# Routing of eight batches inside attention: the merged heads share a bank with the maxima's rows, the routing steps move closer to their heads, and POOL works out six roots

**Profiler page.** The page is one execution under the profiler, slowest core; times in us unless marked ns, Lnnn a source line. Parts: engine busy times, 40 slices in busy tenths (PEclk is TensorE's granted clock), DMA queues, the critical chain, the costliest instruction groups (busy, mean ns, idle before and its releaser), DMA issues.

```text
span 688.9 us, 12080 instructions
## 1 busy us (share of the span) xinstructions
PE 482.5 (70%) x3519; PEld 368.4 (53%) x3519; DVE 384.4 (56%) x1235; ACT 221.6 (32%) x578; POOL 349.4 (51%) x476
## 2 busy tenths in 40 slices
PE   0741898888898430699989994157764499999960
PEld 0630344444443210688877783145553499999950
DVE  8981576788786460154444442689955044444426
ACT  0451065555667310333323331134431122222210
POOL 9394221115556673256545537014444867777730
PEclk9985599888899655799999998597765599999985
DMA  5089989746588697789999723961111799999927
GB/s 184 4 203 244 341 291 298 218 94 155 166 238 279 208 402 285 229 270 313 347 298 309 244 95 106 353 273 55 70 69 61 258 388 360 349 353 361 375 100 276
DMA packets 82915, 163.95 MB, mean 238 GB/s; under 512 B 13070, under 2 KB 58142, under 8 KB 81072
## 3 DMA queue, kind: packets, MB, share of 16 engines
q1 hardware_dynamic: 56832, 106.20, 46.3%
q0 software_dynamic: 13968, 32.29, 12.7%
q10 hardware_dynamic: 12064, 24.84, 12.4%
HBM read 104.94 MB, written 66.78 MB: 249 GB/s over the span
## 4 chain that ended last, share of the span: by engine, by line
PE 32%; DMA 13%; DVE 9%; issue 2%; POOL 2%; ACT 1%; SPq 1%; POOLq 0%; DVEq 0%
PE sc_ps L1790 11%; DMA hd_side<-held 6%; PE hd_ps_up L1246 6%; PE sc_ps L1772 5%; DMA rows<-hd_side_out,hd_side_target 3%; PE hd_ps_out L1252 2%; DMA sc_rows<-rows 2%; PE hd_ps_x L1224 2%; PE sc_ps L1780 1%; DVE sc_rows L1879 1%; PE sc_ps L1740 1%; POOL rows L1393 1%; PE sc_ps L1728 1%; DVE sc_n_stats L1473 1%; DMA listed<-sc_empty,sc_index 1%
## 5 line engine op out<-in xcount | busy, mean ns | idle before, releaser
L1021 DVE TENSOR_REDUCE at_top<-at_ps_top 128x2 f32<-128x512 f32 x128 | 83.2, 685 | 46.4 <-PE at_ps_top L926 45.6
L1393 POOL DMA_INDIRECT rows<-hd_out,hd_rows x64 | 62.2, 972 | 59.3 <-DVE hd_out L1344 36.9
L1093 ACT ACTIVATE at_prob<-at_ps_score 128x512 f32<-128x512 f32 x128 | 72.6, 594 | 51.2 <-PE at_ps_score L944 50.6
L926 PE MATMUL at_ps_top<-e_arena 96*128 96x256 bf16 x256 | 57.6, 315 | 37.2 <-PEq L107 21.9
L1246 PE MATMUL hd_ps_up<-hd_x_turned,e_arena 128*128 128x160 f32 x512 | 82.7, 305 | 0.0
L1790 PEld LDWEIGHTS sc_ps<-sc_t_turned,e_w 128*112 128x112 f32 x672 | 80.6, 180 | 2.6
L1790 PE MATMUL sc_ps<-sc_t_turned,e_w 128*112 128x128 f32 x672 | 82.0, 276 | 0.0
L1246 PEld LDWEIGHTS hd_ps_up<-hd_x_turned,e_arena 128*128 128x128 f32 x512 | 76.1, 192 | 8.7 <-issue 6.2
L682 POOL DMA_INDIRECT held<-e_extended,e_address x64 | 62.4, 975 | 28.4 <-issue 17.7
L682 POOL DMA_INDIRECT listed<-e_extended,e_address x32 | 33.6, 1049 | 69.0 <-DVE e_address L674 61.5
L1381 DVE TENSOR_TENSOR hd_inner<-hd_silu,hd_ps_up 128x160 f32<-128x160 f32 x64 | 20.5, 321 | 81.8 <-ACT hd_silu L1331 81.8
(11 more groups left out here) (266 smaller groups left out, 911.6 us busy)
## 6 DMA issues: line engine op xcount, KB each, us to landing
e_w<-in_weights SPq DMA_DIRECT2D x42, 704.0 KB, 6.0
e_arena<-in_weights SPq DMA_DIRECT2D x52, 384.0 KB, 11.4
held<-e_empty ACTq DMA_DIRECT2D x16, 960.0 KB, 7.2
hd_rows<-held SPq DMA_DIRECT2D x15, 768.0 KB, 10.5
sc_rows<-rows SPq DMA_DIRECT2D x8, 1024.0 KB, 13.8
sc_tile_rows<-listed SPq DMA_DIRECT2D x42, 144.0 KB
parts<-op_parts SPq DMA_DIRECT2D x8, 576.0 KB, 6.7
e_arena<-in_weights ACTq DMA_DIRECT2D x12, 384.0 KB, 4.0
```

Of the source, the lines that this page charges most:

```text
L926: last = nc.tensor.matmul(ps_top[at % TOPS][:, half, :], q_in[n][0:TOP, columns(at, half)], k_in[n][0:TOP, columns(at)], start=True, stop= ...
L1021: nc.vector.reduce_max(top[:, 2 * h:2 * h + 2], ps_top[at % TOPS][:], AX_X).then_inc(top_found, 1)
L1093: nc.scalar.activation(prob[at % RING][:], ps_score[at % SCORES][:], ACT.Exp, scale=scale).then_inc(prob_ready, 1)
L1393: nc.gpsimd.indirect_dma_start(rows_out, to, out_ap, None, bounds_check=TOKENS * LAYER0.chosen - 1, oob_is_err=False).then_inc(semaphore, 16)
```

**Old kernel.**

| | before |
|---|---|
| time, median of 3 runs | 686.94 us (686.65 to 692.87) |
| profiled execution: time, span | 690.62 us, 688.9 us |
| busy over the span: PE, DVE, ACT, POOL | 482.5, 384.4, 221.6, 349.4 us |
| 175 to 200 us (heads): PE, DVE, ACT, POOL busy of 25 us; granted clock | 22.29, 20.92, 16.30, 14.04 us; 0.91 |
| 225 to 250 us: the same | 8.92, 13.49, 5.53, 17.72 us; 0.61 |
| 250 to 275 us: the same | 3.08, 6.45, 0.79, 13.16 us; 0.50 |
| last row of the attention phase's heads weighed (PE) | 229.20 us + 0.64 |
| load of the lists issued; first matmul of the next phase | 275.37 us; 281.21 us |

**Computes.**

```python
x = x + attention(layernorm(x), ctx_2048, ctx_2048, ...)   # 16 heads, softmax, merge by Wm and bm
n = layernorm(x)                          # (x - m) / sqrt(v + 1e-5)
probs = softmax(n @ gate_w.T)             # 64 experts
topk_w, topk_idx = top_k(probs, 8)
x = x + sum over the chosen e of topk_w[e] * (silu(n @ w13[e][:128].T) * (n @ w13[e][128:].T)) @ w2[e].T
...                                       # second layer: attention over columns, 16 experts, 4 chosen
```

**Change tried.** The merged heads (`ps_merged`) move from the bank of the logits and ranks to the bank of the turned maxima, so the merge no longer waits for the logits or ranks of the batch before to be read; it waits instead until the maxima's rows have been kept, and the turning of maxima waits for x to have been added. The turning, keeping and placing of the maxima move one step later. The steps of routing move closer to the heads (for batches 0 to 4 the weights from offset 62 to 57, for batch 6 the merge from 35 to 32), and the scatters get a table of their own. For batches 0 to 5 the reciprocal root of the variance is taken by POOL, in three operations with a power and one for the shift, in place of ten small ones on DVE; batches 6 and 7 stay on DVE.

```diff
--- before.py
+++ after.py
@@ -542,15 +542,11 @@
 
     def pool_scale(self, pool, link, b):
 
-        nc, (full, square, work) = self.nc, (self.work[:, k:k + 1] for k in range(3))
+        nc, full = self.nc, self.work[:, 0:1]
         root, shift = self.scale[:, b % 2, 0:1], self.scale[:, b % 2, 1:2]
         pool.wait_ge(self.known, b + 1)
         link(nc.gpsimd.tensor_scalar(full, self.mean_var[:, 1:2], EPS, None, ALU.add))
         link(nc.gpsimd.tensor_tensor(root, full, self.power[:], ALU.pow))
-        for _ in range(NEWTON - 1):
-            link(nc.gpsimd.tensor_tensor(square, root, root, ALU.mult))
-            link(nc.gpsimd.tensor_scalar(work, square, full, -0.5, ALU.mult, ALU.mult))
-            link(nc.gpsimd.tensor_scalar(root, work, 1.5, root, ALU.add, ALU.mult))
         nc.gpsimd.tensor_scalar(shift, self.mean_var[:, 0:1], root, -1.0, ALU.mult, ALU.mult).then_inc(self.ready, 1)
 
     def act_apply(self, act, b, to, x, normed):
@@ -753,26 +749,25 @@
 
 
 
-    LOAD, SHARE = 26, 34
-    AMID = dict(load=LOAD, share=SHARE, merge=37, add=38, scale=39, norm=42, turn=46, keep=47, score=51, choose=52, expo=55, rank=55,
-                places=57, targets=59, weights=62, scatter=62)
-    LAST_BUT_TWO = dict(AMID, turn=45, keep=46, score=49, choose=49, expo=50, targets=50, rank=50, places=51, weights=51, scatter=53)
-    LAST_TWO = dict(load=LOAD, share=SHARE, merge=35, add=36, scale=37, norm=37, turn=39, keep=39, score=41, choose=41, expo=42, targets=42,
-                    rank=43, places=43, weights=43, scatter=46)
+    AMID = dict(load=26, share=34, merge=37, add=38, scale=39, norm=42, turn=45, keep=46, score=49, choose=50, expo=52, rank=53,
+                places=54, targets=55, weights=57)
+    LAST_BUT_TWO = dict(AMID, score=48, choose=48, expo=49, rank=49, places=50, targets=50, weights=51)
+    LAST_BUT_ONE = dict(load=26, share=31, merge=32, add=33, scale=34, norm=34, turn=36, keep=36, score=38, choose=38, expo=39, targets=39,
+                        rank=40, places=40, weights=40)
+    LAST = dict(load=26, share=34, merge=35, add=36, scale=37, norm=37, turn=39, keep=39, score=41, choose=41, expo=42, targets=42,
+                rank=43, places=43, weights=43)
+    SCATTERS = (57, 58, 60, 61, 62, 64, 65, 66)
+    LAST_SCATTERS = tuple(range(51, 59))
 
     def __init__(self):
-        of_batch = [self.AMID] * (B - 3) + [self.LAST_BUT_TWO] + [self.LAST_TWO] * 2
-        self.batch = {}
+        of_batch = [self.AMID] * (B - 3) + [self.LAST_BUT_TWO, self.LAST_BUT_ONE, self.LAST]
+        self.batch, self.scatters = {}, {}
         for b, offsets in enumerate(of_batch):
             for stage, offset in offsets.items():
                 self.batch[stage, b * H + offset] = b
+            for k, offset in enumerate(self.SCATTERS if b < B - 3 else self.LAST_SCATTERS):
+                self.scatters.setdefault(b * H + offset, []).append((b, k))
         self.end = max(at for _, at in self.batch) + 1
-        self.scatters = {}
-        for b, offsets in enumerate(of_batch):
-            first = b * H + offsets["scatter"]
-            apart = H // 2 if first < B * H - H - 4 else LAYER0.chosen // 2
-            for k in range(LAYER0.chosen):
-                self.scatters.setdefault(first + k % 4 + k // 4 * apart, []).append((b, k))
         self.first_scatter = min(self.scatters)
 
     def __call__(self, stage, at):
@@ -807,9 +802,9 @@
         ps_top = [s.psum(f"ps_top{n}", [P, 2, D]) for n in range(TOPS)]
         ps_score = [s.psum(f"ps_score{n}", [P, 2, D]) for n in range(SCORES)]
         ps_out = s.psum("ps_out", [P, 2, D])
-        ps_rows = s.psum("ps_rows", [P, P])
+        ps_rows_merged = s.psum("ps_rows_merged", [P, 2 * D])
+        ps_rows, ps_merged = ps_rows_merged[:, 0:P], ps_rows_merged[:, D:]
         ps_merge = s.psum("ps_merge", [P, 2 * D])
-        ps_merged = ps_merge[:, 0:D]
         rstd = Rstd(nc, s, "n_")
         E = LAYER0.experts
         routing = RowRouting(nc, s, LAYER0, held, consts, inputs.gate, None, ps_merge[:, D:].rearrange("p (k n) -> p k n", k=2),
@@ -871,7 +866,7 @@
             operands.load(sp, DEEP - 1)
             inputs.load(sp)
             for at in range(-LEAD, END):
-                hh, late = divmod(at + LEAD - 5, HALF)
+                hh, late = divmod(at + LEAD - 6, HALF)
                 if late == HALF - 1 and 0 <= hh < HALVES:
                     place(hh)
                 p, late = divmod(at - HALF - 4, HALF)
@@ -905,12 +900,16 @@
                 nc.gpsimd.tensor_scalar(part[:, 2, :], rest, -1.0, None, ALU.mult).then_inc(parts_cut, 1)
 
             operands.set_rows(nc, pool, DEEP - 1)
+            rstd.pool_start(link)
             for at in range(-LEAD, END + LEAD):
                 if at == steps.first_scatter:
                     held.pool_wait_emptied(pool)
                 hh, late = divmod(at + LEAD, HALF)
                 if late == HALF - 1 and hh < HALVES:
                     cut_tops(hh)
+                b = steps("scale", at)
+                if b is not None and b < B - 2:
+                    rstd.pool_scale(pool, link, b)
                 for b, k in steps.scatters.get(at, ()):
                     routing.pool_scatter(pool, b, k)
 
@@ -931,6 +930,10 @@
                 pe.wait_ge(parts_cut, hh + 1)
                 if hh >= 1:
                     pe.wait_ge(rows_kept, hh)
+                if hh == 1:
+                    pe.wait_ge(lift_known, 1)
+                if hh >= 6 and hh % 2 == 0:
+                    pe.wait_ge(x_ready, hh // 2 - 2)
                 nc.tensor.transpose(ps_rows[0:PARTS * 2 * HALF, :], top_parts[:, hh % 2].rearrange("p i c -> p (i c)"),
                                     consts.identity[:]).then_inc(rows_turned, 1)
 
@@ -961,15 +964,13 @@
 
             def lift_once():
                 pe.wait_ge(inputs.loaded, 48)
+                pe.wait_ge(rows_kept, 1)
                 nc.tensor.matmul(ps_merged[:, 0:1], inputs.w[:], inputs.bias[:, 0:1], start=True, stop=True).then_inc(lift_ready, 1)
 
             def merge(b):
-                if b >= B - 2:
-                    pe.wait_ge(routing.rank_read, b)
-                elif b >= 1:
-                    pe.wait_ge(routing.logits_read, b)
-                else:
-                    pe.wait_ge(lift_known, 1)
+                pe.wait_ge(rows_kept, min(2 * b + 6, HALVES))
+                if b >= 1:
+                    pe.wait_ge(x_ready, b)
                 pe.wait_ge(divided, b + 1)
                 nc.tensor.matmul(ps_merged, inputs.w[:], heads[:], start=True, stop=True).then_inc(merged, 1)
 
@@ -982,7 +983,7 @@
                     weigh(at // 4 - 1, 0)
                 if 4 <= at < B * H + 4 and at % 4 == 3:
                     weigh(at // 4 - 1, 1)
-                hh, late = divmod(at + LEAD - 4, HALF)
+                hh, late = divmod(at + LEAD - 5, HALF)
                 if late == HALF - 1 and 0 <= hh < HALVES:
                     turn_tops(hh)
                 if at == -1:
@@ -1003,8 +1004,6 @@
                     routing.pe_score(pe, b)
                 b = steps("rank", at)
                 if b is not None:
-                    if b + 1 < B - 2:
-                        pe.wait_ge(x_ready, b + 2)
                     routing.pe_rank(pe, b)
             plan.pe_count(pe)
             plan.pe_rows(pe)
@@ -1049,7 +1048,7 @@
                 if b is not None:
                     add(b)
                 b = steps("scale", at)
-                if b is not None:
+                if b is not None and b >= B - 2:
                     rstd.dve_scale(dve, link, b)
                 b = steps("choose", at)
                 if b is not None:
```

**Predicted.** The prediction took POOL's row of the last 32 scatters to bound the end of the attention phase. Gains of 4.2 us (scatters) and 2 us (roots), less 0.7 us (later maxima), made 5.5 us: 681.5 us, range 676.5 to 687.5.

**Effect.** The kernel now needs 1.5% more time.

The changed kernel took 698.24 us (median of 4 runs, 697.89 to 699.31) against 686.88 us of the kernel before: slower, by a ratio of 1.0147 (95% interval 1.0091 to 1.0203). Run again later, beside the experiments, it was at 1.0155 (1.0107 to 1.0203). The prediction was 681.5 us, faster.

The account below looks back on a forecast made before the run.

Parts of the forecast that it names:

- POOL's row of the last 32 scatters sets the end: End of the attention phase: POOL issues 32 scatters without a gap, 226.80 to 267.13 us; the next phase waits for them.
- What counts is when that row begins: Last scatters: batch 7's addresses are ready 4.0 us before POOL needs them, so the row's start decides; gain 4.2 us.
- The landing behind the last scatter: Start of the next phase: it can load its lists only when the last scatter has landed; no size given.
- Batch 4's scatters begin near 222, five heads earlier: Start of POOL's row: batch 4's weights come five heads, some 5.5 us, earlier; row begins 4.8 us sooner.
- the sum: Whole forecast gain: 4.2 us from scatters plus 2 from roots less 0.7 for later maxima, 5.5 us.
- Placing the maxima one step later costs 0.7 us: Heads: maxima placed one step later lengthen waits already there (3.2 us), costing 0.7 us.
- Roots on POOL free 11.6 us of DVE, of which 2 us count: Heads: six roots of 1.94 us leave DVE; PE waited 14.0 us for DVE's maxima but is near full.
- The way to the other side: POOL stalls on a root, or comes late to the cuts: Heads: scores wait for maxima, 0.7 us for each of 14 halves, so 693 us; slower by over 1% given 0.09.

Follow-up runs that it names:

- the four edits undone: The changed kernel with the lift in its old bank, maxima one step earlier, choice at step 52 (exponential 53), batch 6's steps as before: 685.22 us, 0.9939.

**Why the prediction was wrong.**

The kernel became 1.5% slower by the ratio (698.24 us against 686.88 by the medians), where 681.5 us was forecast. The main cause is that the change moved steps onto bad neighbours in engines that work in order; it made the heads end 13.1 us later by the last copy of their output (244.74 less 231.64), and the phase behind them begin 9.85 us later. By stretches, told by POOL's cuts of the maxima (one for every eight heads, sixteen in all): the first cut came 1.0 us later, from the first to the eighth cut took 4.9 us more, from the eighth to the sixteenth 3.2 us more, from there to the last copy 4.0 us more, and from that copy to the next phase 3.3 us less. Three placements did it, each shown by the stretch that shrank in the trace of a run that undid it:

- **The choice of the experts on the step of the next batch's division.** Offset 50 of one batch is offset 34 of the next. DVE then works 3.1 us without a maximum; four times PE stops for 2.74 us, and the merge behind takes 1.22 us instead of 0.70. With the choice alone put back two steps (and the exponential one), the second half of the heads took 72.5 us instead of 81.4 (79.9 in a second trace of the changed kernel), the granted clock from 135 to 215 us was 0.95 instead of 0.87, and the kernel was at 1.0037 of the kernel before (1.0005 to 1.0069) instead of 1.0155.
- **Maxima turned, kept and placed one step later.** In the first half of the heads this cost some 6 us: with the lift (the one-column product of the biases) in its old bank, putting these steps back shortened it from 67.3 to 60.4 us, and it took 66.6 to 68.6 us in all six traces with the late step, 60.4 to 63.2 us in the three with the early one. How the step does it is shown in part only. The scores at the starts of eights wait for the DMA that places the maxima, up to 1.7 us on PE there, but these waits were 2.8 us in all, before 2.4; the larger part is that PE was busy longer with the same heads (55.6 us against 52.2), at a granted clock of 0.76 instead of 0.81. With the lift and these steps put back the kernel was at 1.005; with the bank part alone (merge and lift in the bank of the maxima's rows, its waits, the late step) on the kernel before it was at 1.011. The lift's own wait is 0.94 us. The 6 us of half clock behind it are not its doing: with the four edits undone the lift made nothing wait, and the granted clock was 0.50 from 88 to 94 us all the same.
- **Batch 6's division ahead of batch 5's choice.** DVE waited 7.12 us for batch 6's data and held up batch 5's addresses, PE's last weighing and ACT's last copy of output. With batch 6's steps alone put back the last copy followed the last cut by 19.5 us instead of 24.7, the first matmul of the next phase by 67.1 us instead of 71.0, and the kernel was at 1.0076.

With all of them and the lift put back, what is left of the change (own bank for the merge, roots on POOL, closer steps, the scatters' table) made the kernel faster than before, 685.22 us, 0.9939 (0.9901 to 0.9976), where the changed kernel on the same chip was at 1.0155. That the four edits together hold the whole loss is shown by this pair. The runs that undid one thing in the changed kernel ran on another chip than this pair, without the changed kernel beside them; the one with the lift alone put back was at 1.0064, 0.9% better, though of the stretches only the second half of the heads was shorter by 2 us or more (78.3 us), long after the lift is worked out. So a trace's stretch can differ by some 3 us, and a ratio by some tenths of a per cent, without the edit as its reason. Their intervals overlap too, so which of the placements costs most isn't settled, nor is which part of what is left brings the gain.

Point by point:

- *POOL's row of the last 32 scatters sets the end.* This held: the next phase's list load waits for the count of landed scatters, and its first matmul came 14.5 to 16.7 us behind the last scatter in all nine traces (15.0 before, 15.9 after the change).
- *What counts is when that row begins.* This step failed. The prediction took the row to be without a gap and let only batch 7's addresses bind. Batch 5's addresses bound: after the change POOL was idle for 2.87 us just before batch 5's first scatter, waiting for them. With lift and maxima's steps put back the row began at 223.63 us, 3.2 us earlier than before, but batch 5's first scatter only 0.25 us earlier (236.63 against 236.88), the last one 0.3 us earlier (265.88 against 266.17), and the next phase 1.4 us later, as its first matmul came 16.7 us behind the last scatter. From batch 5's first scatter on the row has no gap of its own, 29.1 to 29.6 us to the last scatter in every trace.
- *The landing behind the last scatter.* SyncE issues 20 loads of weights behind the last batch's output, and from then on the DMA engines are full, at 412 to 418 GB/s in stretches of 5 us from 260 to 280 us in the changed kernel; scatters and loads share them. From the first of these loads to the next phase's first matmul took 42.3 us after the change (248.76 to 291.06), 42.9, 42.3, 43.3 and 43.4 in the runs that undid the maxima's steps, the choice, batch 6's steps and all of them, and 45.5 before. How much earlier the scatters would land without the loads was not tried.
- *Batch 4's scatters begin near 222, five heads earlier.* The mechanism was there: they came 12.8 us after the sixteenth cut (232.82 less 220.02), before 15.8. But the cut itself was 9.05 us late, which the sum had at 0.7 less 2 us of gain. The sum had no term for steps of two batches that now meet on one engine.
- *Placing the maxima one step later costs 0.7 us.* Mis-sized: some 6 us. The cost was taken from 3.2 us of waits on PE's matmuls; nothing was put down for a lower clock. The granted clock from 86 to 135 us fell from 0.90 to 0.79, and was 0.90 with the lift and the early steps put back, 0.83 with all four put back.
- *Roots on POOL free 11.6 us of DVE, of which 2 us count.* No gain from them can be seen in the heads, but no run moved the roots alone. The later eights took 72.8 us with roots on DVE (the bank part alone on the kernel before) and 72.5 us with roots on POOL (the choice alone put back), with choice and division on the same steps in both; the other steps and the scatters differ, and could hide a gain. What stops PE is a clump of DVE work between two maxima, and the root was not in the worst one.
- *The way to the other side: POOL stalls on a root, or comes late to the cuts.* The direction was right and the mechanism wrong. POOL waited 15.9 us for variances in all, but PE's turnings waited only 0.5 us for POOL's cuts (its weight loads 1.4 us), and where the choice alone was put back, roots and scatters stayed on POOL and the later eights were 8.9 us shorter. The ways that held were not named, as the prediction did not look at which steps of two batches now fall together (50 and 34 plus 16; 127 ahead of 128).

The Trainium skill, TensorE: Matmul & The Clock Gate, section "HAM oscillation — how this bites in real kernels", tells of a matmul loop in which PE waits for DMA between groups of matmuls and starts each next group at half rate. The trace shows the same order of events behind waits for DVE: 1.22 us for a merge behind each of four stops of 2.74 us, where others took 0.70. It is not a fixed outcome here: in the second trace of the changed kernel one of the four merges behind such stops took 0.70 us.

**What to carry to other kernels.**

In a kernel that is one long walk of steps with engines that work in order, moving a step to an earlier offset is judged by what stands beside it on each engine, taken modulo the period of the batches, and by whether something that can wait for a DMA now stands ahead of something that can't. Price a stop of PE by the stop and the slower matmuls behind it. And when a change is a bundle, undo its parts one by one: here the bundle lost 1.5%, and four small edits taken back turned it into a gain of 0.6%. Undo them beside the whole bundle, on the same chip: here a single edit that can explain 2 us at most came out 0.9% better than the bundle on another chip.

**What the runs showed that was not expected.**

- Moving 1.1 us of DVE work (the choice) by two steps changed the second half of the heads by 7 to 9 us, while that half took as long with 1.94 us of roots a batch on DVE as with the roots on POOL (72.8 and 72.5 us, in kernels that differ in other steps as well).
- A wait of DVE in the last batches (7.12 us) reached the DMA queue: the last copy of the heads' output, and with it the 20 loads of weights, came some 5 us later, though neither needs anything from DVE's division.
- The merge in the bank of the maxima's rows seems to pay: the bank part alone shortened the later eights from 78.2 to 72.8 us, in one trace each, in the same kernel in which it lengthened the first ones by 6.0 us. It moves the merge's bank and the step of the maxima at once, and the two were not tried apart; the later eights were as short (72.2 us) with the early step, in the kernel with four edits undone.
- A power on POOL took 0.57 us for 128 values (one per partition), the whole root with its shift 1.26 us (134.98 to 136.24), against 1.94 us on DVE. It is three operations in all, the shift included: an addition, the power and the shift.
